# Edges in dense groups of 512 through gather, norm and sum to DRAM, read back by window

**Trace summary.** The page is one execution under the profiler, slowest core; times in us unless marked ns, Lnnn a source line. Parts: engine busy times, 40 slices in busy tenths (PEclk is TensorE's granted clock), DMA queues, the critical chain, the costliest instruction groups (busy, mean ns, idle before and its releaser), DMA issues.

```text
span 644.6 us, 16385 instructions
## 1 busy us (share of the span) xinstructions
PE 589.9 (92%) x3723; PEld 445.2 (69%) x3723; DVE 571.7 (89%) x1492; ACT 569.7 (88%) x1328; POOL 455.5 (71%) x598
## 2 busy tenths in 40 slices
PE   1039999998999989999999999999899999999997
PEld 0027777776777767776777767777677777777786
DVE  6679899998899989999799989999799999999974
ACT  0876799997999989998999989999899999999992
POOL 1668877877687877887688775778678788688310
PEclk9999999999999999999999999999999999999999
DMA  6474778777878868877787877886787787874324
GB/s 214 135 218 116 235 235 257 241 233 228 259 226 252 264 204 245 258 232 218 235 255 218 256 221 222 258 257 202 230 251 234 239 261 221 266 242 137 109 100 152
DMA packets 148369, 142.38 MB, mean 221 GB/s; under 512 B 55375, under 2 KB 93516, under 8 KB 148308
## 3 DMA queue, kind: packets, MB, share of 16 engines
q10 hardware_dynamic: 52338, 99.64, 46.4%
q1 hardware_dynamic: 86562, 22.85, 15.5%
q0 software_dynamic: 9408, 19.29, 9.9%
HBM read 90.51 MB, written 51.20 MB: 220 GB/s over the span
## 4 chain that ended last, share of the span: by engine, by line
PE 76%; DMA 6%; DVE 5%; issue 4%; ACT 4%; POOL 2%; ACTq 2%; SPq 0%; DVEq 0%; POOLq 0%
PE ps_o L968 26%; PE ps_u L955 23%; PE ps_h L948 13%; PE ps_h L940 11%; DMA xs_t<-in_x,pair_t 5%; PE ps_o L964 4%; ACT h_t L832 3%; POOL xs_t L429 1%; DVE o_t L687 1%; ACTq L315 1%; DVE stats L586 1%; DVE m_lo L641 1%; DVE stats L494 1%; ACTq L811 1%; ACT hT L845 1%
## 5 line engine op out<-in xcount | busy, mean ns | idle before, releaser
L429 POOL DMA_INDIRECT xs_t<-in_x,pair_t x294 | 285.8, 972 | 84.4 <-issue 66.0
L832 ACT ACTIVATE h_t<-x_t,nbias,rstd 128x128 f32<-128x128 f32 x784 | 321.6, 490 | 3.1 <-issue 2.5
L968 PEld LDWEIGHTS ps_o<-w_sb,uT 128*128 128x128 f32 x1568 | 198.0, 191 | 69.6 <-issue 69.2
L443 POOL TENSOR_SCALAR z_t<-xs_t,rstd,nbias 128x128 f32<-128x128 f32 x282 | 166.8, 595 | 74.5 <-DVE nbias L612 52.8
L968 PE MATMUL ps_o<-w_sb,uT 128*128 128x128 f32 x1568 | 215.9, 281 | 0.0
L955 PE MATMUL ps_u<-hT,w_sb 128*128 128x512 f32 x392 | 204.9, 604 | 11.7 <-ACT hT L845 11.7
L687 DVE TENSOR_TENSOR o_t<-ps_o,x_t 128x512 f32<-128x512 f32 x196 | 134.1, 684 | 44.1 <-PE ps_o L968 40.7
L494 DVE BATCH_NORM_STATS2 stats<-x_t 128x6 f32<-128x256 f32 x392 | 146.8, 417 | 0.0
L940 PE MATMUL ps_h<-ident,h_t 128*128 128x128 f32 x784 | 118.6, 274 | 19.7 <-issue 19.7
L850 ACT ACTIVATE uT<-ps_u,b_sb 128x512 f32<-128x512 f32 x196 | 133.1, 679 | 2.3 <-PE ps_u L955 2.3
L948 PE MATMUL ps_h<-sel,m_hi 128*128 128x344 f32 (+1 forms) x392 | 125.1, 333 | 10.5 <-DVE m_lo L641 10.5
(11 more groups left out here) (73 smaller groups left out, 177.6 us busy)
## 6 DMA issues: line engine op xcount, KB each, us to landing
out<-o_t ACTq DMA_DIRECT2D x97, 512.0 KB
x_t<-in_x ACTq DMA_DIRECT2D x91, 512.0 KB, 5.3
ea_t<-in_edge_attr SPq DMA_DIRECT2D x294, 64.0 KB
pair_t<-in_pairs SPq DMA_DIRECT2D x294, 1.0 KB
xs_t<-in_x,pair_t POOLq DMA_INDIRECT x294, 3.2
x_t<-in_x SPq DMA_DIRECT2D x6, 512.0 KB, 5.2
x_t<-in_x ACTq DMA_DIRECT2D x2, 256.0 KB
out<-o_t ACTq DMA_DIRECT2D x1, 256.0 KB
```

Of the source, the lines that this page charges most:

```text
L429: pool.indirect_dma_start(out=xs_t[:, p, w, :], out_offset=None, in_=x, in_offset=bass.IndirectOffsetOnAxis(ap=pair_t[:, p, w, 0:1], axis= ...
L443: last = nc.gpsimd.tensor_scalar(z_t[:, p % Z_SLOTS, w, :], xs_t[:, p, w, :], rstd[:, k, q:q + 1], nbias[:, k, q:q + 1], ALU.mult, ALU.add)
L832: last = sc.activation(h_t[:, c % H_SLOTS, j, :], x_t[:, c, j, :], ACT.Relu, bias=nbias[:, k, o + j:o + j + 1], scale=rstd[:, k, o + j:o + ...
L968: last = te.matmul(ps[:, 128 * j:128 * j + 128], uT[:, c % 4, 128 * j:128 * j + 128], w2_sb[:], start=(j == 0 and not with_b2), stop=(j == ...
```

**Timings so far.**

| | before |
|---|---|
| time, median of 3 runs | 648.6 us (647.81 to 648.79) |
| profiled execution: its time, its span | 646.33 us, 644.6 us |
| TensorE matmul busy | 589.9 us (92%) |
| VectorE busy | 571.7 us (89%) |
| ScalarE busy | 569.7 us (88%) |
| GpSimd busy | 455.5 us (71%) |
| of it gathers (L429) | 285.8 us, 294 of them, 972 ns each |
| of it edge norms (L443) | 166.8 us, 282 of them |
| VectorE edge statistics (L586) | 61.1 us, 147 of them |
| VectorE edge sums (L634) | 54.1 us, 98 of them |
| DMA | 142.38 MB, mean 221 GB/s |

**Task.**

```python
h = jnp.maximum(_layernorm(x, axis=-1), 0.0)
msg = jax.nn.relu(h[src] + edge_attr)
agg = jax.ops.segment_sum(msg, dst, num_segments=x.shape[0])
t = (1.0 + eps) * h + agg
t = jax.nn.relu(t @ W1 + b1)
out = x + t @ W2 + b2
```

**Change tried.** Edges are taken densely, in 49 groups of 512 in their own order, four consecutive edges to a partition. A new input `indices` holds source and destination in this layout. Each group is gathered, normed and summed with its attributes once, the destination is written beside the 128 features as a float, and the rows (132 floats) go to a DRAM buffer `msgs`. The windows of 128 slots are then read from `msgs` at the found starts; `m_hi` is still made by ScalarE and `m_lo` by VectorE, from the tile that was read. The first three groups go through while the search runs; later ones ride on the steps of the blocks, four blocks to a group, three groups ahead. GpSimd instead of VectorE now takes the difference of destination and base (`rel`). The search also tests that each window's start lies within the groups that are stored by then. Some lags are shorter.

```diff
+GROUP = 128 * TILES
+N_GROUPS = -(-EDGES // GROUP)
+ROW = D + 4
+AHEAD = 3
+CARRIERS = TILES * (N_GROUPS - AHEAD)
-ATTR_LAG = 4
-EDGE_LAG = 6
+GATHER_LEAD = 3
+Z_LAG = 5
+SUM_LAG = 7
 NORM_LAG = 5
-SUM_LAG = 5
-HIGH_LAG = 6
-SELECT_LAG = 6
-LOW_LAG = 7
-PE_LAG = 10
-COPY_LAG = 11
+RELATIVE_LAG = 3
+HIGH_LAG = 4
+SELECT_LAG = 5
+LOW_LAG = 5
+PE_LAG = 8
+COPY_LAG = 9
...
-STORE_LAG = 18
+STORE_LAG = 16
...
+    msgs = nc.dram_tensor("msgs", (EDGES, ROW), fp32).ap()
...
+            def load_messages(p, slot):
+                at_least(sp, lo_ready, p - V_SLOTS + 1)
+                sp.load(start_regs, starts[0:1, bass.ds(p * WINS, WINS)])
                 for w in range(WINS):
                     s = sp.snap(start_regs[w], min_val=0, max_val=EDGES - WIN_EDGES)
-                    sp.dma_start(tile[:, c // 2, w, :], source[bass.ds(s, WIN_EDGES), :]).then_inc(loaded[c // 2], 16)
+                    sp.dma_start(v_t[:, slot, w, :], msgs[bass.ds(s, WIN_EDGES), :]).then_inc(v_loaded[slot], 16)
+
+            def group(i, q):
+                ...
+                sp.wait_ge(v_ready, g + 1)
+                ...
+                    sp.dma_start(msgs[bass.ds(g * GROUP, GROUP), :].rearrange("(p j) f -> p (j f)", j=TILES), z
+                                 ).then_inc(v_stored, 16)
+                if not known or g + EA_SLOTS < N_GROUPS:
+                    load_attr(g + EA_SLOTS, q % EA_SLOTS)
+                if not known or g + UB < N_GROUPS:
+                    sp.dma_start(ind_t[:, q, :, :].rearrange("p s j -> p (s j)"), indices[bass.ds((g + UB) * 128, 128), :]
+                                 ).then_inc(ind_loaded[q], 16)
+                sp.wait_ge(v_stored, 16 * g + 16)
+                for b in range(0 if known and g == 0 else 4 if known and g == N_GROUPS - 1 else 2):
+                    load_messages(2 * g - 2 + b, (2 * q - 2 + b) % V_SLOTS)
...
             def step(i, c):          # GpSimd
-                run(gather, i, c)
-                if not by_dve(i, c - EDGE_LAG):
-                    run(normalise_edges, i, c, EDGE_LAG)
+                run_edges(gather_ahead, i, c, -GATHER_LEAD)
+                if (c - RELATIVE_LAG) % 2 == 1:
+                    run(relative, i, c, RELATIVE_LAG)
+                run_edges(normalise_edges, i, c, Z_LAG)
+
+            pool.wait_ge(s_ind, 16)
+            for g in range(AHEAD):
+                for j in range(TILES):
+                    gather(g, 0, j)
+                if g > 0:
+                    normalise_early(g - 1)
+            for c in range(GATHER_LEAD):
+                gather_ahead(0, c)
+            normalise_early(AHEAD - 1)
...
             last.then_inc(s_pos, 1)  # VectorE, in the search
+            early_edge_stats(0)
             dve.wait_ge(s_posT, 1)
...
+            early_edge_scales(0)
+            early_nodes(0)
+            early_sum(0)
+            early_edge_stats(1)
+            early_scales(0)
+            early_edge_scales(1)
+            early_nodes(1)
+            early_sum(1)
+            early_scales(1)
...
             def edge_high(i, c):     # ScalarE
-                s = c // 2 % M_SLOTS
-                act.wait_ge(v_ready, pair_no(i, c) + 1)
+                p, s = c // 2, c // 2 % M_SLOTS
+                act.wait_ge(v_loaded[p % V_SLOTS], 16 * WINS * (i * (UP // V_SLOTS) + p // V_SLOTS + 1))
                 at_least(act, psh_ready, 2 * (pair_no(i, c) - M_SLOTS + 1))
-                sc.activation(m_hi[:, s, :, :], z_t[:, c // 2 % Z_SLOTS, :, :], ACT.Relu).then_inc(hi_ready, 1)
+                sc.activation(m_hi[:, s, :, :], v_t[:, p % V_SLOTS, :, 0:D], ACT.Relu).then_inc(hi_ready, 1)
```

More of the change, by code:

```diff
@@ L33 @@
 EP, EC = 125, 200
+GROUP = 128 * TILES
+N_GROUPS = -(-EDGES // GROUP)
+LAST_ROWS = (EDGES - (N_GROUPS - 1) * GROUP) // TILES
+ROW = D + 4
+AHEAD = 3
+CARRIERS = TILES * (N_GROUPS - AHEAD)
+assert LAST_ROWS * TILES == EDGES - (N_GROUPS - 1) * GROUP
 X_EARLY = 12
@@ L38 @@
 UP = U // 2
+BATCH = 4
+UB = U // BATCH
 H_SLOTS = 12
-Z_SLOTS = 6
+Z_SLOTS = 3
+EA_SLOTS = 3
+V_SLOTS = 6
 M_SLOTS = 4
@@ L49, with gnn_layer @@
 G_DENSE = 4
[L50 to L53, removed]
+assert X_EARLY >= EARLY and UB % Z_SLOTS == UB % EA_SLOTS == AHEAD % Z_SLOTS == UP % V_SLOTS == 0
 B2_BY_DVE = 12
-B2_LAG = 10
-EARLY_NORM = {"search": ((), (0, 1), (2, 3, 4)), "step": {3: (5, 6, 7, 8), 5: (9, 10), 7: (11,)}}
-ATTR_LAG = 4
-EDGE_LAG = 6
+B2_LAG = 9
+GATHER_LEAD = 3
+Z_LAG = 5
+SUM_LAG = 7
 NORM_LAG = 5
-SUM_LAG = 5
-HIGH_LAG = 6
-SELECT_LAG = 6
-LOW_LAG = 7
-PE_LAG = 10
-COPY_LAG = 11
[L70 to L73, removed]
-STORE_LAG = 18
+RELATIVE_LAG = 3
[4 more added lines that the diff above has]
+COPY_LAG = 9
+UP_LAG = 9
+RELU_LAG = 10
+DOWN_LAG = 11
+ADD_LAG = 12
+STORE_LAG = 16
 ROUNDS = (N_BLOCKS - (U - STORE_LAG)) // U
-def gnn_layer(nc, x, pairs, dst_flat, edge_attr, w1, b1, w2, b2, eps, out):
+def gnn_layer(nc, x, pairs, dst_flat, indices, edge_attr, w1, b1, w2, b2, eps, out):
     fp32 = mybir.dt.float32
@@ L110, in gnn_layer @@
         x_t = sb("x_t", [128, U, TILES, D], fp32)
-        pair_t = sb("pair_t", [128, UP, WINS, 2], i32)
-        ea_t = sb("ea_t", [128, UP, WINS, D], fp32)
-        xs_t = sb("xs_t", [128, UP, WINS, D], fp32)
+        pair_t = sb("pair_t", [128, 2], i32)
+        ind_t = sb("ind_t", [128, UB, 2, TILES], i32)
+        ea_t = sb("ea_t", [128, EA_SLOTS, TILES, D], fp32)
+        xs_t = sb("xs_t", [128, UB, TILES, D], fp32)
         h_t = sb("h_t", [128, H_SLOTS, TILES, D], fp32)
-        z_t = sb("z_t", [128, Z_SLOTS, WINS, D], fp32)
+        z_t = sb("z_t", [128, Z_SLOTS, TILES, ROW], fp32)
+        v_t = sb("v_t", [128, V_SLOTS, WINS, ROW], fp32)
         m_hi = sb("m_hi", [128, M_SLOTS, WINS, D], fp32r)
@@ L123, in gnn_layer @@
         NN = BATCH * TILES
[L124 to L128, removed]
+        NS = NN + TILES
+        stats = sb("stats", [128, UB, NS, 3], fp32)
+        std = sb("std", [128, UB, NS], fp32)
+        rstd = sb("rstd", [128, UB, NS], fp32)
+        nbias = sb("nbias", [128, UB, NS], fp32)
+        e_stats = sb("e_stats", [128, AHEAD, TILES, 3], fp32)
+        e_std = sb("e_std", [128, AHEAD, TILES], fp32)
+        e_rstd = sb("e_rstd", [128, AHEAD, TILES], fp32)
+        e_nbias = sb("e_nbias", [128, AHEAD, TILES], fp32)
+        warm = sb("warm", [128, 1], fp32)
         ident = sb("ident", [128, 128], fp32)
@@ L161, in gnn_layer @@
         row = sb("row", [1, STARTS], fp32)
-        gap = sb("gap", [1, STARTS], fp32)
+        gap = sb("gap", [1, 2, STARTS], fp32)
+        reach = sb("reach", [1, STARTS], fp32)
         low = sb("low", [1, 3], fp32)
@@ L174, in gnn_layer @@
         s_prm = sem("params_loaded")
+        s_ind = sem("first_indices_loaded")
         s_pool = sem("pool_constants")
@@ L191, in gnn_layer @@
         x_loaded = [sem(f"x_loaded{i}") for i in range(U // 2)]
-        pair_loaded = [sem(f"pair_loaded{i}") for i in range(UP)]
-        ea_loaded = [sem(f"ea_loaded{i}") for i in range(UP)]
-        xs_gathered = [[sem(f"xs_gathered{i}_{k}") for k in range(2)] for i in range(UP)]
+        ind_loaded = [sem(f"ind_loaded{i}") for i in range(UB)]
+        ea_loaded = [sem(f"ea_loaded{i}") for i in range(EA_SLOTS)]
+        xs_gathered = [[sem(f"xs_gathered{i}_{k}") for k in range(2)] for i in range(UB)]
+        v_stored = sem("v_stored")
+        v_loaded = [sem(f"v_loaded{i}") for i in range(V_SLOTS)]
+        e_stats_ready = sem("e_stats_ready")
+        e_std_ready = sem("e_std_ready")
+        e_scales_ready = sem("e_scales_ready")
         stored = [sem(f"stored{i}") for i in range(O_SLOTS)]
@@ L278, in b2_by_dve, with run_edges, group_no, group_use @@
             return isinstance(i, int) and i * U + c >= N_BLOCKS - B2_BY_DVE
-        def by_dve(i, c):
-            return isinstance(i, int) and i * U + c < DVE_EDGES
+        def run_edges(stage, i, c, lag=0):
+            i, c = i + (c - lag) // U, (c - lag) % U
+            if not isinstance(i, int) or 0 <= i * U + c < CARRIERS:
+                stage(i, c)
+        def group_no(i, c):
+            return i * UB + c // BATCH + AHEAD
+        def group_use(i, c, slots):
+            return (c // BATCH + AHEAD) % slots, i * (UB // slots) + (c // BATCH + AHEAD) // slots
+        def edges_alone(i, c):
+            return isinstance(i, int) and i * U + c < EARLY
+        def nodes_alone(i, c):
+            return isinstance(i, int) and i * U + c >= CARRIERS
         def is_early(i, c):
@@ L322, in _, with load_attr @@
             dst_rows = dst_flat.rearrange("(p c) -> p c", c=EC)
+            def load_attr(g, slot):
+                if isinstance(g, int) and g == N_GROUPS - 1:
+                    sp.dma_start(ea_t[0:LAST_ROWS, slot, :, :].rearrange("p j f -> p (j f)"),
+                                 edge_attr[g * GROUP:EDGES, :].rearrange("(p j) f -> p (j f)", j=TILES)
+                                 ).then_inc(ea_loaded[slot], 16)
+                else:
```

(193 more changed lines are left out.)

55 lines of the change are left out of this document (17 added, 38 removed).

**Estimate beforehand.** TensorE was taken to set the pace from 42 us on, at 2.98 us a block. With the start about even and half the stalls gone, 648.6 - 5 = 643.6 us; predicted 643.5 us, range 635 to 652.

**After the run.** Change in run time: -1.4%.

| | before | after |
|---|---|---|
| time, median of 5 runs | 648.06 us (647.37 to 648.79) | 639.48 us (638.97 to 642.53) |
| profiled execution: its time, its span | 646.33 us, 644.6 us | 642.53 us, 640.7 us |

The ratio is 0.9855, 95% interval 0.9807 to 0.9903: faster by 8.6 us in the medians. The profiled execution of after was the longest of its five, 3 us above their median.

A forecast was written before the change was run, and what follows sets the result against it.

The forecast's parts named there:

- TensorE's floor: On TensorE in an undisturbed stretch: 2.98 us a block, unchanged because none of the change's instructions runs there.
- some 17 us of losses: On TensorE from 42 to about 641 us: 599 us against 582 us of blocks; about 5 us lost in the filling.
- lighter work on engines that TensorE does not wait for: GpSimd and VectorE lose a third of gathers, edge statistics and norms; in the steady part only TensorE's stalls can shrink.
- the stalls at the loop turns: Losses at intervals of a loop round; TensorE's waits for ScalarE's hT sum to 9.8 us between 100 and 600 us.
- a late gather of 5.74 us: In the kernel before, the chain of waits ahead of a TensorE stall begins with this gather.
- ScalarE's own share: The part of TensorE's stalls due to ScalarE, expected to stay because ScalarE is as full as before; no separate size.
- The term of 5 us: Gain in the steady part: half of TensorE's stalls taken away, 5 us.
- The start: Way to TensorE's first message product: about even, at 40 to 46 us, against 42.01 us in the kernel before.
- A fuller pipeline behind it: After the first message product the pipeline was expected to be fuller; no size given.
- 648.6 - 5: The forecast's sum for the whole kernel: 648.6 us less 5 us of stalls gives 643.6 us.
- The named danger: First sums wait behind GpSimd's gathers and the store's receipt; TensorE starts 8 us later, stalls stay: about 656 us; slower 0.25.
- The round trip through DRAM: Storing and rereading edge rows adds about 20 MB, but has several blocks of lead and should hide.

**Why the prediction was right, and where its reason was not.**

**The main cause of the measured gain is the place of ScalarE's loop body in the program.** Before, at each of five turns of the hardware loop, ScalarE's sequencer took up no instruction for 2.67 to 2.84 us after its branch, and in each of these gaps a piece of program of 8,192 bytes began to move; TensorE, which sets the pace at 2.98 us a block, lost 12.0 us there in all. In the kernel after, the same five gaps are 0.27 to 0.30 us, no such packet begins in the rounds from 166.71 to 525.02 us, and TensorE loses nothing. The body has become 9 records shorter and begins 16 later (both counted in the trace). That it is the place was shown on both kernels: with 30 empty instructions ahead of ScalarE's loop, the kernel before, its edges untouched, took 637.7 us instead of 651.02 us, and with 94 the stalls were back (649.02 us against 647.57 us); with 64 ahead of it, the kernel after went back to 648.14 us (the kernel before beside it: 651.02 us), and with 128 it took 640.6 us (647.57 us). The traces show the fetch and the wait together, with a gap of 2.5 to 2.8 us against 0.3 us. Why a loop body at one place needs fetches at each turn and at another none, they do not show.

**The prediction was 643.5 us, in a range of 635 to 652; 639.48 us were measured.** Direction and range held, and so did the frame: TensorE's floor stays (2.98 us a block before, 2.987 us after), some 17 us of losses are all that can be won, and lighter work on engines that TensorE does not wait for wins little. VectorE's busy time fell by 76 us and GpSimd's by 133 us; TensorE's time for a block stayed.

**The step whose reason failed is the cause and size of the stalls at the loop turns.** The prediction saw that losses came once per loop round, put their beginning to a late gather of 5.74 us, and took half away, 5 us, because ScalarE's own share would stay. The gather was only what the chain of waits showed some 12 us earlier; it was not the cause, since the kernel before with 30 empty instructions kept all its gathers and lost 0.5 us at those turns instead of 12.0. ScalarE's own share was the whole, and it went. The term of 5 us measured 12.0 us. That the whole of it went in this change is luck as far as the forecast goes: nothing in the prediction placed ScalarE's program, and 64 empty instructions undo it.

**The start was called about even, and cost some 3 to 8 us.** The first message product was expected at 40 to 46 us and came at 46.70 us, 4.7 us later than before. The prediction held the way of the first edges to be the long one: two groups normed, summed, stored and read back, on a GpSimd queue with some 20 gathers (it issued 21 before 46.70 us, mostly about 1.25 us apart). The store and the read-back did not hold TensorE: the rows of the first three windows were back by 33.8 us. What held it is the order of the other engines. ScalarE norms the rows of 12 node blocks ahead of its first `m_hi`, in the kernel before from 20.76 to 40.86 us, in the kernel after from 22.89 to 43.62 us. They begin later because the first group's statistics hold VectorE in the search until 15.4 us, and the last of them wait because VectorE, with three edge groups to serve and a wait for GpSimd's norms behind its gathers (till 27.1 us) in between, ends its node statistics at 34.04 us instead of 23.37 us. VectorE's selection matrix and `m_lo` then follow at 45.06 and 46.02 us. "A fuller pipeline behind it" did not come either: in the profiled run TensorE waited another 3.2 us for the fourth block's `hT`, which stood on ScalarE behind statistics of a gather that took 7.12 us in the chain of waits:

```profile
51.08 7.12 DMA xs_t<-in_x,ind_t
```

At block 18 the kernel was 7.6 us behind. In the other two profiled runs with the dense edges it was at block 18 at 110.4 and 112.0 us, against 106.2 to 107.8 us in the three with edges by window. So the sum was not 648.6 - 5 but, in the profiled runs, 7.6 us lost and 12.0 us won: 4.4 us, near the 3.8 us between the two profiled executions. The medians differ by 8.6 us; the profiled execution of after was the longest of its five, and what the start cost in the other four no trace shows. That 643.5 us lay so near is luck: a cost of the start that was put at nothing and a gain that was put at 5 us instead of 12 us offset each other.

**The named danger half came.** The feared case was a start 8 us later while the stalls stay, 656 us. A late start came, of 3 to 8 us; with the stalls put back by 64 empty instructions the kernel took 648.14 us, a ratio of 0.9972 to the kernel before.

**What stays open** is what the dense edges are worth by themselves. With stalls in both kernels the ratio is 0.9972 (0.9941 to 1.0003); without stalls in both, after has a ratio of 0.9855 and before with 30 empty instructions one of 0.9802, and their intervals overlap. In the traces the kernel before with 30 empty instructions still lost 2.4 us to TensorE's floor between blocks 18 and 182, the kernel after 0.3 us, so the lighter engines may be worth some 2 us there; one trace each does not show it. The round trip through DRAM with its 20 MB more (142.38 to 162.21 MB) is in no wait of TensorE between 100 and 600 us. That the smaller stalls of the kernel after with 64 empty instructions (8.5 us against 12.0 us) are owed to VectorE's spare time is only argued.

**What to carry to other kernels.**

Losses that recur once per round of a hardware loop are to be looked for at the branches first: for each engine, compare the time of its branch with that of the next instruction its sequencer takes up, and see whether the queue of the kind `instruction` has packets in the steady rounds (here 23 between 170 and 510 us, or none). Before a gain is put down to a change in the work, move the loop body by some empty instructions in both kernels; here that alone was worth 2.0%, where the whole change seemed to give 1.5%. A gap of 2.5 to 2.8 us on ScalarE, which is 93 to 94% busy in the windows of before, cost TensorE 1.6 to 3.9 us at each turn, also where VectorE was only 77% busy.

**What the runs showed of the hardware.**

Not every engine pays at its turn: in the kernel before VectorE's next instruction came 0.32 us after its branch at 227.14 us, with a body of 283 records, while ScalarE, with one of 362, waited 2.84 us at the same turn.

TensorE's granted clock fell to 0.50 of full, for 3.41 us, behind some of its waits. In the kernel after it did so once between the first and the last product, behind the 3.2 us wait in the filling: the up-product took 2.07 us, where 1.02 to 1.07 us are usual. The timeline and the windows of after (columns as above; the clock is third from the end):

```profile
60.52 2.07 PE L1075 MATMUL ps_u<-hT,w_sb 128*128 128x512 f32 x2 [3.17 <-ACT hT L950]
```

```profile
60.40:63.80 3.40, 3.28 (x9) 2.25 (x10) 2.64 (x10) 2.23 (x5) 0.47 (x2) 0.51 0.42 99
63.80:70.00 6.20, 6.20 (x42) 4.74 (x41) 3.99 (x10) 1.88 (x3) 5.50 (x10) 1.00 0.60 166
```

In the kernel before with 94 empty instructions it fell at two of the five turns, behind waits of 2.06 and 2.05 us, and there TensorE lost 3.93 and 3.89 us, at the other three 1.78 to 1.94 us. In the kernel before itself it stayed at 1.00 at all five turns, also behind a wait of 2.18 us. So part of what a stall costs can be the clock: of the 13 timings of the kernel before around 651.02 us, the two at a mean granted clock of 1.000 took 646.84 and 647.47 us, the longest, at 0.991, took 653.68 us.
